# First layer of a two-layer cross-attention: transposed probabilities from stacked queries and keys instead of transposes and normalising

**Trace summary.** One profiled execution on the slowest core, in us unless ns is written; L12 is line 12 of the kernel. 1 busy time (PEld: TensorE's weight loads), 2 busy tenths in 40 slices (PEclk: granted clock), 3 DMA queues, 4 the chain that ended last, 5 costly groups with the idle time before them and its releaser, 6 DMA issues.

```text
span 1279.1 us, 23614 instructions
## 1 busy us (share of the span) xinstructions
PE 1238.4 (97%) x7742; PEld 1032.3 (81%) x7742; DVE 744.4 (58%) x1363; ACT 630.7 (49%) x2013; POOL 445.8 (35%) x391
## 2 busy tenths in 40 slices
PE   8999988999999999999999999999999999999986
PEld 8999976787777777777788888888888888888864
DVE  4334457666666666665446666666666666666653
ACT  4323425444444444444655655555665555656530
POOL 1200014333241423323244443544435444454331
PEclk9999999999999999999999999999999999999997
DMA  6788622232231313235233231312213122130111
GB/s 235 251 299 301 236 50 50 71 91 87 58 104 46 114 44 99 70 116 154 71 120 92 56 90 42 89 27 74 73 43 89 31 77 67 49 98 22 58 61 43
DMA packets 105354, 123.08 MB, mean 96 GB/s; under 512 B 43579, under 2 KB 69163, under 8 KB 104975
## 3 DMA queue, kind: packets, MB, share of 16 engines
q1 hardware_dynamic: 101551, 104.80, 27.4%
q0 software_dynamic: 3680, 16.78, 3.8%
HBM read 82.95 MB, written 37.26 MB: 94 GB/s over the span
## 4 chain that ended last, share of the span: by engine, by line
PE 77%; DVE 3%; ACT 3%; issue 2%; POOL 1%; SPq 0%; DMA 0%; DVEq 0%; ACTq 0%; POOLq 0%
PE a_proj_ps L1260 40%; PE a_t_ps L1202 10%; PE a_s_ps L1179 10%; PE a_o_ps L1237 6%; PE a_t_ps L1218 5%; PE a_g_ps L1218 4%; ACT a_e L993 2%; PE a_s_ps L1260 1%; ACT a_pT L966 1%; DVE a_o_hl L1019 1%; DVE a_prod L1065 1%; DVE a_row_max L1031 0%; PE a_t_ps L1260 0%; DMA a_pT<-a_pipT 0%; DVE a_q_hl L1137 0%
## 5 line engine op out<-in xcount | busy, mean ns | idle before, releaser
L815 POOL TENSOR_TENSOR a_e<-a_e,a_den 128x616 f32<-128x616 f32 (+1 forms) x160 | 191.3, 1195 | 588.3 <-DVE a_den L1053 588.3
L1260 PE MATMUL a_proj_ps<-x_hl,wq_hl 128*128 128x512 f32 x1200 | 306.4, 400 | 3.2 <-PEq L123 3.2
L1260 PE MATMUL a_proj_ps<-a_o_hl,wo_hl 128*128 128x512 f32 x1155 | 297.6, 402 | 5.6 <-DVE a_o_hl L1019 5.6
L1260 PEld LDWEIGHTS a_proj_ps<-x_hl,wq_hl 128*128 128x128 f32 x1200 | 217.9, 189 | 61.5 <-issue 16.9
L1260 PEld LDWEIGHTS a_proj_ps<-a_o_hl,wo_hl 128*128 128x128 f32 x1155 | 210.7, 190 | 61.4 <-issue 12.6
L966 ACT ACTIVATE a_pT<-a_t_ps 96x1024 f32<-96x1024 f32 x160 | 163.5, 1022 | 154.6 <-PE a_t_ps L1202 90.2
L993 ACT ACTIVATE a_e<-a_s_ps,a_row_max 128x73 f32<-128x73 f32 x640 | 194.2, 337 | 0.0
L1179 PE MATMUL a_s_ps<-a_key_bd,a_q_hl 128*128 128x308 f32 x960 | 174.6, 317 | 5.0 <-issue 2.7
L1202 PEld LDWEIGHTS a_t_ps<-a_ident,a_e 128*96 128x96 f32 x1280 | 141.7, 126 | 41.0 <-issue 30.2
L1202 PE MATMUL a_t_ps<-a_ident,a_e 128*96 128x128 f32 x1280 | 167.4, 274 | 2.1 <-ACT a_pT L966 2.1
L1179 PEld LDWEIGHTS a_s_ps<-a_key_bd,a_q_hl 128*128 128x128 f32 x960 | 139.0, 189 | 12.9 <-issue 7.5
(11 more groups left out here) (103 smaller groups left out, 1333.1 us busy)
## 6 DMA issues: line engine op xcount, KB each, us to landing
a_res<-xT SPq DMA_DIRECT2D x40, 256.0 KB, 3.0
x1T<-a_outs SPq DMA_DIRECT2D x40, 256.0 KB, 3.1
a_xraw<-x1T SPq DMA_DIRECT2D x40, 256.0 KB, 2.8
a_xraw<-xT SPq DMA_DIRECT2D x35, 256.0 KB, 2.8
a_res<-x1T SPq DMA_DIRECT2D x35, 256.0 KB, 3.2
outT<-a_outs SPq DMA_DIRECT2D x35, 256.0 KB, 3.1
keys<-kst SPq DMA_DIRECT2D x20, 308.0 KB, 3.5
a_key_bd<-keys SPq DMA_DIRECT2D x320, 19.2 KB, 2.2
```

The lines of the kernel that those rows point to most:

```text
L815: nc.gpsimd.tensor_tensor(v, v, r.unsqueeze(3).to_broadcast([P, 2, HG, keys_of(layer)]), ALU.mult).then_inc(prob_done, 1)
L1260: mm = nc.tensor.matmul(bank, w[:, a, k, c * P:(c + 1) * P], rhs[:, b, k, :], start=(k == 0 and a == b == 0), stop=(k == k_of - 1 and a == 1))
```

**Timings so far.**

| | us |
|---|---|
| median of the runs | 1281.21 |
| the profiled execution | 1280.84 (span 1279.1) |
| PE busy / weight loads | 1238.4 (97%) / 1032.3 (81%) |
| DVE busy | 744.4 (58%) |
| ACT busy | 630.7 (49%) |
| POOL busy | 445.8 (35%) |
| granted TensorE clock, mean | 0.991 |
| chain that ended last | PE 77%, DVE 3%, ACT 3% |

**Computes.**

```python
# layer 0
q, k, v = heads(x @ Wq.T), heads(text @ Wk.T), heads(text @ Wv.T)       # all 77 tokens
probs = softmax(q @ k.T * 32**-0.5)
x = merge(probs @ v) @ Wo.T + bo + x
# layer 1: 73 text tokens, 4 image tokens
probs_t = softmax(q @ k_t.T * scale)
qsem = l2norm(probs_t @ text)
probs_ip = softmax(q @ k_ip.T * scale + 0.5 * qsem @ l2norm(ip).T) * mask
out = (merge(probs_t @ v_t) + merge(probs_ip @ v_ip)) @ W_out + b_out + x
```

**Patch.** In layer 0 the transposed probabilities are computed a second time from the operands, as exp(K q - lse), in one matmul for each head. The stacked keys have 98 rows: 32 of the high part, 32 of the high part again, 32 of the low part, and two rows of ones; the stacked queries have the high part, the low part, the high part, and high and low part of the negative log of the sum (with the maximum). Queries go to DRAM and come back stacked. The eviction applies Exp in place of Copy. Scores in the old orientation stay, for the maxima and the sums. The log is a guess from the bits of the sum with two Newton steps, on ACT and POOL; a DVE transpose and four DMAs put it in place. In layer 0 normalising on POOL and the reciprocal on DVE go. Layer 1 keeps transposes, reciprocal and normalising.

```diff
-    PV_LAG = (6, 8)
+    T_LAG = (5, 4)
+    PV_LAG = (7, 8)
+    STACK = 3 * D + 2
+    KS_PARTS = ((0, 3), (3, G))
...
+        def t_units(*a):
+            return [u for layer in range(2) if (u := of(*a, lag=T_LAG[layer], count=2 * G, layers=(layer,)))]
+        def lse_unit(*a, lag):
+            return of(*a, lag=lag, count=G, stride=2, layers=(0,))
+        def stack_unit(*a):
+            return of(*a, lag=2, count=G, stride=2, layers=(0,))
...
+        def load_key_stack(sp, m, part):
+            g0, g1 = KS_PARTS[part]
+            for r, hl in enumerate((0, 0, 1)):
...
+                sp.dma_start(dst.bitcast(F32), src).then_inc(ks_in[part], 16)
+        def place_lse(sp, m, par, g, layer):
+            sp.wait_ge(lseT_done, G * m + g + 1)
...
+            for q in range(P // BLK):
+                sp.dma_start(rows[:, :, q, :].bitcast(F32), pipT[q * BLK:q * BLK + 2]).then_inc(lse_in, 16)
...
+        def negative_lse(pool, m, par, g, layer):
...
+            for step in range(2):
+                pool.wait_ge(log_exp, 3 * q + 2 + step)
+                tt(log_e, log_e, den[:, b], ALU.mult).then_inc(lse_step, 1)
+                pool.wait_ge(lse_step, 6 * q + 2 * step + 1)
+                tt(log_n, log_n, log_e, ALU.subtract).then_inc(lse_step, 1)
...
+            tt(hi, by_head(row_max[:, b]), by_head(log_n), ALU.add).then_inc(lse_step, 1)
+            tt(log_e, row_max[:, b], log_n, ALU.add).then_inc(lse_step, 1)
+            pool.wait_ge(lse_step, 6 * q + 6)
+            tt(lo, by_head(log_e), hi.bitcast(F32), ALU.subtract).then_inc(lse_done, 1)
...
+        def store_queries(pool, m, par, g):
+            pool.wait_ge(q_lo, G * m + g + 1)
+            pass_gate(pool, m, STORE_AT[g])
+            pool.dma_start(queries[par][g], q_hl[:, :, g].bitcast(F32)).then_inc(qd_out[g], 16)
+        def load_query_stack(pool, m, par, g, layer):
+            ring = (par * G + g) % 2
+            pool.wait_ge(qd_out[g], 16 * (m + 1))
+            if not (isinstance(m, int) and m == 0 and g < 2):
+                pool.wait_ge(t_ready, 10 * m + 2 * g - 2)
+            pass_gate(pool, m, LOAD_AT[g])
+            for r, hl in enumerate((0, 1, 0)):
+                src = queries[par][g].rearrange("(h d) e s -> d h e s", d=D)[:, :, hl]
+                pool.dma_start(q_st[r * D:(r + 1) * D, ring].bitcast(F32), src).then_inc(qs_in[ring], 16)
...
-                        nc.scalar.activation(buf[0:WIN, 2 * hp:2 * hp + 2, :], t_ps[0:WIN], ACT.Copy).then_inc(t_copied, 1)
+                        rows, what = ((L, ACT.Exp), (WIN, ACT.Copy))[layer]
+                        nc.scalar.activation(buf[0:rows, 2 * hp:2 * hp + 2, :], t_ps[0:rows], what,
+                                             bias=log_c[0:rows, 1:2] if layer == 0 else 0.0).then_inc(t_copied, 1)
+                    if u := lse_unit(*a, lag=3):
+                        log_step(u[0], u[2])
...
+            def log_guess(m, mp, g):
...
+                act.wait_ge(den_done, 10 * m + 2 * g + 2)
+                nc.scalar.activation(log_n, den[:, (mp * G + g) % 2].bitcast(I32), ACT.Identity, scale=-LOG_UNIT,
+                                     bias=log_c[:, 0:1]).then_inc(log_exp, 1)
+                act.wait_ge(log_exp, 3 * q + 1)
+                nc.scalar.activation(log_e, log_n, ACT.Exp).then_inc(log_exp, 1)
+            def log_step(m, g):
+                q = G * m + g
+                act.wait_ge(lse_step, 6 * q + 2)
+                nc.scalar.activation(log_e, log_n, ACT.Exp, bias=1.0).then_inc(log_exp, 1)
...
+            def transpose_lse(m, mp, g, layer):
...
+                nc.vector.transpose(pipT[:], lse_blocks).then_inc(lseT_done, 1)
...
+                    if u := lse_unit(*a, lag=3):
+                        transpose_lse(*u)
...
+            def log_probs(m, mp, i, layer):
...
+                if hp == 0:
+                    pe.wait_ge(qs_in[ring], stack_count(m, mp, g))
+                    pe.wait_ge(lse_in, 16 * (P // BLK) * (G * m + g + 1))
...
+                for hh in range(2):
+                    h = 2 * hp + hh
+                    mm = nc.tensor.matmul(t_ps[0:L, hh, :], k_st[0:STACK, g, h * L:(h + 1) * L], q_st[0:STACK, ring, h, :],
+                                          start=True, stop=True)
+                mm.then_inc(t_ready, 1)
...
-                        output_bank(n, prev, c, KC - 2 if split else KC - 1)
+                        output_bank(n, prev, c, KC - 2 if c == 0 or split else KC - 1)
...
+                            if c == 0:
+                                pe.wait_ge(o_lo, G * n)
                             project(out_bank(c), wo_hl, o_of, c, range(KC - 1, KC)).then_inc(op_ready, 1)
```

More of the change, by code:

```diff
@@ L19 @@
+import math
 from contextlib import ExitStack
@@ L45 @@
 EPS = 1e-12
+LOG_UNIT = math.log(2.0) / 2 ** 23
+LOG_BIAS = math.log(2.0) * (127 - 0.043)
 WIN = 96
@@ L64, in program @@
     gram = nc.dram_tensor("gram", (B, L, L), F32, kind="Internal").ap()
+    queries = [nc.dram_tensor(f"queries{i}", (G, P, 2, S), F32, kind="Internal").ap() for i in range(2)]
     split_weights = [nc.dram_tensor(f"split_weights{i}", (P, 2, KC, C), F32, kind="Internal").ap() for i in range(2)]
@@ L77, in program @@
                       split_weights, wq_hl, wo_hl, x_hl, craw)
[L78 to L79 removed]
+        attention_block(nc, [xT, x1T, outT], split_weights, [L0_bo, L1_bo], keys, values, queries, mask, values_ip,
+                        gram, wq_hl, wo_hl, x_hl)
 def context_block(nc, ctxT, weights, later_weights, x0, keys, values, values_ip, gram, split_weights, wq_hl, wo_hl, x_hl, craw):
@@ L350, in evac @@
                                          bank[:, 0:HALF].rearrange("p (b l) -> p b l", l=L)[:, :, 0:n],
-                                         ACT.Copy, scale=1.0 if j == K0 else SCALE).then_inc(k_hi, 1)
+                                         ACT.Copy, scale=SCALE).then_inc(k_hi, 1)
                 elif j == KIP:
@@ L620, in attention_block @@
         pipT = sb("pipT", [P, HT, BLK])
-        e = sb("e", [P, G, E_ROW])
+        e0 = sb("e0", [P, E_ROW])
+        with ExitStack() as early:
+            q_st = early.enter_context(nc.sbuf_tensor("a_q_st", [P, 2, HG, S], F32R))
+            k_st = early.enter_context(nc.sbuf_tensor("a_k_st", [P, G, GL], F32R))
+        e14 = sb("e14", [P, G - 1, E_ROW])
+        prod = sb("prod", [P, HT, L])
+        e = [e0[:]] + [e14[:, g] for g in range(G - 1)]
         pT = [sb(f"pT{i}", [P, HG, S]) for i in range(2)]
@@ L647, in attention_block @@
         y_out = sem("y_out")
+        qd_out = [sem(f"qd_out{g}") for g in range(G)]
+        qs_in = [sem(f"qs_in{i}") for i in range(2)]
+        ks_in = [sem(f"ks_in{i}") for i in range(len(KS_PARTS))]
+        log_exp, lse_step, lse_done, lseT_done, lse_in, gate_done = sem("log_exp"), sem("lse_step"), sem("lse_done"), sem("lseT_done"), sem("lse_in"), sem("gate_done")
         att_done = sem("att_done")
@@ L656, in attention_block @@
         pip_blocks = bass.AP(pip[:].tensor, pip[:].offset, [list(pip[:].ap[0]), [N_IP, HT], [1, BLK]])
-        e_v = [e[:, g, 0:NT * GL].rearrange("p (t h l) -> p t h l", t=NT, h=HG) for g in range(G)]
+        log_n, log_e = logit[:, 0:NT].rearrange("p a n -> p (a n)"), logit[:, NT:2 * NT].rearrange("p a n -> p (a n)")
+        gate = pip[:, HT * N_IP + BLK - N_IP - 1:]
+        lse_cols = pip[:, 0:2 * HT].rearrange("p (a e) -> p a e", e=2)
+        lse_blocks = bass.AP(pip[:].tensor, pip[:].offset, [list(pip[:].ap[0]), [2, HT], [1, BLK]])
+        e_v = [e[g][:, 0:NT * GL].rearrange("p (t h l) -> p t h l", t=NT, h=HG) for g in range(G)]
         g_bank = [t_ps[:, 0, 0:NT * WIN].rearrange("p (t l) -> p t l", t=NT), g_ps[:]]
@@ L755, in attention_block @@
         tail_res = [x_hl[:, 0, c, :].bitcast(F32) for c in range(KC)]
-        tail_outs = [e[:, c, 0:S] for c in range(KC)]
+        tail_outs = [e[c][:, 0:S] for c in range(KC)]
         TAIL = {0: [(0, [0])], 1: [(0, [1]), (1, [0, 1])], 2: [(2, [0, 1])], 3: [(0, [2]), (1, [2]), (2, [2]), (3, [0, 1, 2])],
@@ L800, in pair_view, with softmax_cols @@
             g, tp = divmod(i, 2)
-            return e_v[g][:, 2 * tp:2 * tp + 2, :, 0:keys_of(layer)]
+            return e_v[g if layer == 1 else 0][:, 2 * tp:2 * tp + 2, :, 0:keys_of(layer)]
+        def softmax_cols(tile, m, par, i, layer):
+            g, tp = divmod(i, 2)
+            if layer == 1:
+                return tile[:, 0, 0:2 * HG]
+            return tile[:, (par * G + g) % 2, tp * 2 * HG:(tp + 1) * 2 * HG]
         def split_x_lo(pool, n, k, par):
@@ new lines, in attention_block, with pass_gate @@
+        STORE_AT, LOAD_AT = (0, 1, 3, 4, 6), (2, 5, 7, 8, 9)
+        def pass_gate(pool, m, at):
+            if not first(m, at):
+                pool.wait_ge(gate_done, 10 * m + at)
+            nc.gpsimd.tensor_tensor(gate, gate, gate, ALU.mult).then_inc(gate_done, 1)
+        def store_queries(pool, m, par, g):
+            pool.wait_ge(q_lo, G * m + g + 1)
```

(106 more changed lines are left out.)

59 lines of the change are left out of this document (38 added, 21 removed).

**Outcome.** Run time went up by 11.5%.

The changed kernel takes 1427.07 us (median of 4 runs, 1423.8 to 1430.7), against 1280.57 us before: the ratio is 1.1145, with a 95% interval of [1.1125, 1.1164]. The profiled execution took 1423.8 us, with a span of 1422.0 us.

The account below looks back on a forecast made before the run. The prediction took TensorE to bound the first layer: 29 us saved on its units, less 4 us for lags, the output projection's wait and the change of layers, leaves 25 us off 1281, so 1256 us, range 1245 to 1276 us.

Parts of the forecast that it names:

- What bounds the stage: Middle of the first layer: TensorE is the bound, busy 468.14 of 470.00 us at full clock, so its time per slot counts.
- The saving in a unit: First layer: two matmuls (0.47 us) replace eight transposes (0.83 us), saving 0.36 us a unit, 29 us over 8 x 10 units.
- GpSimd's extra work: First layer, each two-unit group: four DMA issues and seven short operations, about 5.7 us in two slots, off the path.
- The chain: First layer, from the sums through ACT, POOL, DVE transpose and DMA to rows in place: 8 of 9.5 us, mostly holds.
- The strongest way to the other side: Rows about 1 us late in each of 40 groups, change of layers 20 us more: 1312 us; chance of slower 0.10.
- Ends of the stage: Later lags, the output projection's wait and the change of layers may together cost 4 us.

**Why the prediction was wrong.**

The main cause of the measured outcome: in the first layer TensorE waits for the two rows with the negative log of the sum at three of five groups, and its clock falls to 1.2 GHz behind the waits. With that wait taken away (and the two rows left out of the matmuls), but every transfer left in, the kernel took 1276.8 us in place of 1427.1. A half below is one batch in one layer; it has five groups of two units.

- **What bounds the stage, right.** The forecast was that TensorE is busy all the time, so that whatever shortens its work shortens the half. Without the wait a half of the first layer took 53.2 us against 57.5 before.
- **The saving in a unit, right in kind, a little small.** It was forecast as 0.83 us of transposes less 0.47 us for two matmuls, 0.36 us. The matmuls took 0.46 us. The half gained 4.3 us in ten units, or 0.43 us each: the scores behind them take their place faster too, 0.84 us to the next projection against 0.93 before.
- **GpSimd's extra work, right.** It was forecast at 5.7 us for each group, off the path. In the stretch that was read its four issues and seven short operations took 3.9 us.
- **The chain, the step that failed.** The forecast was 8 of 9.5 us from the end of the sums to the rows in place, so that it "mostly holds". At the longest stand it took 425.47 - 407.53 = 17.9 us, and TensorE was there after 11.8. Up to the transposed rows it took 5.3 us, so the arithmetic was no trouble. The rest stood in the forecast as "a DMA", with no price of its own, and took 12.7 us: 2.9 us until SyncE came to the issue, in order behind a reload of x that waits for GpSimd; 2.8 us for the four issues one after the other; and 7.0 us until they were used, with the queries' reload that GpSimd had just issued and two transfers of 256 KB from SyncE under way. At the 18 stands of six halves the first of these was 2.7 to 4.5 us and the last 4.7 to 7.0 us.
- **Which of the two delays.** Both, and they hang together. With a quarter of the queries' bytes and the issue as late as ever the kernel took 1297.3 us, and the rows were used 1.3 to 2.6 us after their last issue. With prompt issue by ScalarE and all the bytes it took 1342.4 us, and where TensorE stood the rows were used 3.4 to 8.8 us after it. Both together gave 1264.8 us and no wait to speak of. But with the rows only taken one slot earlier in SyncE's program, and all the bytes, they were used 3.0 to 3.7 us after the last issue, and the stands for them shrank to 0.8 to 1.5 us; that kernel took 1366.8 us since the values came late in their place. So the queries' bytes alone do not set the landing. Whether SyncE's own reloads are the rest of it was not tried.
- **The strongest way to the other side, named but far too small.** It was rows about 1 us late in each of 40 groups and 20 us at the change of layers, 1312 us. TensorE stood 3.1 to 6.2 us for the rows at three groups of each half between the first and the last, and the fall of the clock was left out: one half has 14.3 us of such stands and takes 22 us more than without the wait. The other 8 us are the slower clock by the traces: TensorE's matmuls in that half were busy for 61.1 us at 0.84 of the clock, and for 53.2 us at 1.00 without the wait. No run held the clock up through the stands.
- **Ends of the stage, forecast at 4 us, far too small as well.** By VectorE's first step on the queries of each half, the first half took 10 us more than before in the run with prompt rows and few bytes (51.5 against 41.5 us), and the seven halves behind it gained 28 us. So even with the rows in time, and a quarter of the bytes, the kernel took 1264.8 us beside 1276.0 before on that chip, 11 us less where 25 were forecast. Without the wait and with all the bytes, by the same step, 11 us were lost in the first half and 13 us at the change of layers, where TensorE stood for 7.9 us before a product with the values; the six halves between gained 25 us, so next to nothing was left.

**What to carry to other kernels.**

When a change puts a small DMA into a chain that the bottleneck engine waits for, price it from the end of the data to the waiting instruction: the place in the issuing engine's program (what does that engine wait for just before?), the issues one after the other, and the landing with the engines as full as the change itself makes them. Here the same four small DMAs were used 1.3 us after their issue in one run and 8.8 us in another. An engine that was 99.6% busy at full clock also pays for each stand twice, by the stand and by the slow matmuls behind it. And a reorder in an in-order queue moves the wait on: taking the rows earlier brought them almost in time, and made the values 6 to 8 us late.

**What the runs showed of the hardware.**

- Four DMAs of 4 KB from one on-chip tile to another, where TensorE stood for them for 0.3 us or more between the second and the seventh half of the first layer: with all of the queries' bytes in flight they were in use 4.7 to 7.0 us after their last issue on SyncE's queue in the changed kernel (18 stands), 3.0 to 3.7 us when SyncE's program took them one slot earlier (6 stands), and 3.4 to 8.8 us on ScalarE's queue (14 stands). With a quarter of those bytes it was 1.3 to 2.6 us on SyncE's queue (13 stands), and 3.4 us at the one stand on ScalarE's. Each such issue took 0.63 to 0.64 us of its queue in the median.
- TensorE's granted clock read 0.50 (1.2 GHz) from 425.4 to 430.0 us, right behind a stand of 6.15 us, and 0.92 over the 8 us that followed. With no stand it stayed at 1.00 through 200 us with the DMA engines at 0.86 to 0.88.
